# Waiting for the low half of x on the first gate and up product of each expert tile

**Trace summary.** The page is one execution under the profiler, slowest core; times in us unless marked ns, Lnnn a source line. Parts: engine busy times, 40 slices in busy tenths (PEclk is TensorE's granted clock), DMA queues, the critical chain, the costliest instruction groups (busy, mean ns, idle before and its releaser), DMA issues.

```text
span 607.9 us, 18533 instructions
## 1 busy us (share of the span) xinstructions
PE 575.1 (95%) x5887; PEld 466.1 (77%) x5887; DVE 479.1 (79%) x1454; ACT 413.0 (68%) x1060; POOL 387.7 (64%) x419
## 2 busy tenths in 40 slices
PE   8889899999999999999999999998899999999991
PEld 3558679888898898888888889876677777777770
DVE  4657788878878688798877776687688899999993
ACT  4876876878768778787686775832266666666661
POOL 1146768879888888878787877776300355555563
PEclk9998999999999999999999999989999999999996
DMA  7826333243243332423222020011444578877853
GB/s 227 295 80 174 92 111 122 80 132 116 92 135 79 114 115 62 148 83 129 90 87 86 14 87 24 32 45 63 146 128 135 175 222 237 235 238 233 243 179 112
DMA packets 55681, 78.99 MB, mean 130 GB/s; under 512 B 7202, under 2 KB 46370, under 8 KB 55588
## 3 DMA queue, kind: packets, MB, share of 16 engines
q1 hardware_dynamic: 37300, 48.56, 26.4%
q0 software_dynamic: 6912, 18.88, 10.2%
q10 hardware_dynamic: 11376, 10.36, 4.9%
HBM read 44.48 MB, written 33.29 MB: 128 GB/s over the span
## 4 chain that ended last, share of the span: by engine, by line
PE 78%; issue 7%; POOL 6%; DVE 4%; ACT 3%; DMA 1%; POOLq 0%; DVEq 0%; ACTq 0%
PE ps L832 12%; PE ps L705 9%; PE ps L597 7%; PE ps L632 6%; PE ps L528 5%; PE ps L727 5%; PE ps L855 4%; PE ps L652 3%; PE ps L585 3%; PE ps L636 3%; PE ps L844 3%; PE ps L821 3%; POOL kv_lo L1577 2%; PE ps L568 2%; PE ps L558 2%
## 5 line engine op out<-in xcount | busy, mean ns | idle before, releaser
L1577 POOL TENSOR_TENSOR kv_lo<-kv,kv_hi 128x512 f16<-128x512 f32 x64 | 80.9, 1265 | 30.2 <-ACT kv_hi L972 29.5
L1643 POOL DMA_INDIRECT toeplitz_lo<-y_slots,slots x44 | 42.5, 965 | 81.0 <-DMA y_slots<-kv 61.6
L832 PE MATMUL ps<-w_gate_up_hi,toeplitz_hi 128*128 x316 | 84.0, 314 | 1.4 <-DVE toeplitz_hi L1482 1.1
L1565 POOL TENSOR_TENSOR kv<-ctx_t_sb,v_t 128x512 f32<-128x512 f32 x60 | 64.9, 1090 | 16.0 <-ACT v_t L962 15.9
L1609 POOL DMA_INDIRECT x_slots<-x_norm,slots x60 | 65.0, 1084 | 15.1 <-issue 14.3
L942 ACT ACTIVATE probs<-ps,row_neg_max 128x128 f32<-128x128 f32 x256 | 71.5, 391 | 0.3 <-DVE row_neg_max L1150 0.3
L597 PEld LDWEIGHTS ps<-v_ones,probs_t 128*128 128x128 f32 x512 | 62.2, 192 | 2.2
L597 PE MATMUL ps<-v_ones,probs_t 128*128 128x17 f32 x512 | 60.7, 256 | 0.0
L1537 POOL TENSOR_TENSOR ln_rstd<-ln_var,minus_half 128x1 f32<-128x1 f32 x48 | 30.3, 632 | 43.1 <-DVE ln_var L1105 43.1
L632 PE MATMUL ps<-kv_hi,toeplitz_hi 128*128 128x128 f16 x256 | 56.7, 221 | 1.3 <-POOL kv_lo L1577 0.7
L632 PE MATMUL ps<-kv_hi,toeplitz_lo 128*128 128x128 f16 x256 | 56.6, 221 | 0.0
(11 more groups left out here) (238 smaller groups left out, 2058.0 us busy)
## 6 DMA issues: line engine op xcount, KB each, us to landing
stage<-in_w_units SPq DMA_DIRECT2D x36, 512.0 KB, 3.7
x_slots<-zeros SPq DMA_DIRECT2D x15, 512.0 KB
toeplitz_hi<-x_slots SPq DMA_DIRECT2D x40, 128.0 KB, 2.8
y_slots<-stage ACTq DMA_DIRECT2D x40, 128.0 KB
y_slots<-kv ACTq DMA_DIRECT2D x39, 128.0 KB
kv_hi<-x_slots SPq DMA_DIRECT2D x20, 128.0 KB
x_slots<-zeros SPq DMA_DIRECT2D x1, 2432.0 KB
kv_lo<-x_slots SPq DMA_DIRECT2D x19, 128.0 KB
```

The lines of the kernel that those rows point to most:

```text
L832: last = nc.tensor.matmul(psum[2 + t % 2][:, 0:2 * INTER], bxT[a][t % 2][:, kc, :], egu[b][:, bass.ds(e, 1), kc, :].rearrange("p a n -> p ...
L1565: nc.gpsimd.tensor_tensor(kv[g % 2][:], cs.broadcast_to([P, SIDE, SIDE, SIDE]), vs.broadcast_to([P, SIDE, SIDE, SIDE]), ALU.mult).then_inc ...
L1577: nc.gpsimd.tensor_tensor(flat(kvh[1][g % 2]), kv[g % 2][:].rearrange("p h j i -> p (h j i)"), flat(kvh[0][g % 2]), ALU.subtract).then_inc ...
L1643: pool.indirect_dma_start(out=yg[n][j], out_offset=None, in_=ybuf[0:(last_tile(row, j) + 1) * P], in_offset=bass.IndirectOffsetOnAxis(ap=s ...
```

**Timings so far.**

- three runs: 607.63, 609.69, 611.21 us
- the profiled execution: span: 607.9 us
- the profiled execution: own time: not listed apart from its span
- busy PE / PEld / DVE: 575.1 / 466.1 / 479.1 us
- busy ACT / POOL: 413.0 / 387.7 us
- mean granted TensorE clock: 0.987 of full speed
- chain that ended last, by engine: PE 78%, issue 7%, POOL 6%, DVE 4%, ACT 3%, DMA 1%
- L832 (gate and up), share of that chain: 12%

**Reference program.**

```python
x = x + attention(layernorm(x))            # 16 heads of 16, rope, causal
x = x + gated_conv(layernorm(x), ctx)      # per-group Toeplitz products, skip
x = x + ffn(layernorm(x))

def ffn(x):                                # x: 2048 x 256
    topk_w, topk_idx = top_k(softmax(x @ gate_w.T), 4)
    topk_w = topk_w / topk_w.sum(-1)       # combine: one column per expert
    shared = silu_mul(x @ shared_gate_up.T, 704) @ shared_down.T
    shared = shared * sigmoid(x @ shared_gate_vec.T)
    for w_gu, w_d, cw in 16 experts:
        acc += silu_mul(x @ w_gu.T, 176) @ w_d.T * cw[:, None]
    return shared + acc
```

**Modification.** In gate_up the wait of TensorE for the low half of x is no longer an instruction ahead of the others; it is put on the first multiplication of the tile, with the same count. The diff also replaces the rules that gave each engine's order of pieces in the first part (ORDER, DRAIN, PREPARE, LOAD and the pieces inserted by hand) by lists, TURNS, in which the order is written out, and reads them by turns().

```diff
             def gate_up(t):
                 if t < 2:
                     emptied(2 + t)
-                t_xlo.wait(pe, t)
                 t_inner.wait(pe, t - 2)
                 e = experts[t]
                 for kc in range(KC):
                     for a, b, first, end in products(kc == 0, kc == KC - 1):
                         last = nc.tensor.matmul(psum[2 + t % 2][:, 0:2 * INTER], bxT[a][t % 2][:, kc, :],
                                                 egu[b][:, bass.ds(e, 1), kc, :].rearrange("p a n -> p (a n)"),
                                                 start=first, stop=end)
+                        if kc == 0 and first:
+                            last.wait_op(t_xlo.sem, t + 1, "sem-ge")
                 last.then_inc(t_gu.sem, 1)
...
-            for s in range(DRAIN_FROM):
-                for name, behind in ORDER["PE"]:
-                    if 0 <= s - behind < NB:
-                        pieces[name](s - behind)
-                    if (s, name) in first_rows:
-                        keep_busy(*first_rows[(s, name)])
-            for name, row in DRAIN["PE"]:
+            for name, row in turns("PE"):
+                if name in ("idle7", "idle0"):
+                    keep_busy(row, int(name[-1]))
+                    continue
                 pieces[name](row)
                 if (name, row) in table_after:
                     table_after[name, row]()
...
+def turns(engine):
+    return [(t.split(":")[0], int(t.split(":")[1])) for t in TURNS[engine].split()]
```

More of the change, by code:

```diff
@@ L48 @@
 RING = 3
-ORDER = {n: [(p.split(":")[0], int(p.split(":")[1])) for p in pieces.split()] for n, pieces in {
[10 rows of a table removed]
-}.items()}
-DEPTH = 8
-PREPARE = {(2,4): (2,), (2,14): (3,), (2,24): (4,), (3,6): (5,), (3,10): (6,), (3,16): (7,), (3,20): (8,),
[4 rows of a table removed]
-PREPARE_LO = {(2,9): (2,), (2,15): (3,), (2,30): (4,), (2,40): (5,), (3,30): (6,7), (3,42): (8,),
[4 rows of a table removed]
-LOAD = {(1,2): (3,4), (2,2): (5,6,7,8), (3,2): (9,10,11,12), (4,2): (13,14,15,16), (5,2): (17,18), (6,2): (19,20),
-    (7,2): (21,22,23), (8,2): (24,25), (9,2): (26,27), (10,2): (28,29), (11,2): (30,31), (12,2): (32,33,34),
-    (13,2): (35,),}
+TURNS = {
[31 rows of a table added]
+    "ACT":
[31 rows of a table added]
+    "DVE":
[51 rows of a table added]
+    "POOL":
[26 rows of a table added]
+}
 PSUM_ORDER = (
@@ L99, in wait @@
             eng.wait_ge(self.sem, row * self.per + (self.per if k is None else k))
-DRAIN_FROM = NB + 1
-DRAIN = {n: [(p.split(":")[0], int(p.split(":")[1])) for p in pieces.split()] for n, pieces in {
[21 rows of a table removed]
-}.items()}
 LATE_BANKS = (
@@ L471, in _ @@
             load_unit(2)
-            pieces = {"load_x": load_x, "load_ctx": load_ctx, "store_shared": store_shared}
+            pieces = {"x": load_x, "c": load_ctx, "acc": store_shared, "zero": clear, "unit": load_unit}
             sp.wait_ge(s_filled, 3)
[L474 to L483, removed]
+            for name, n in turns("SP"):
+                pieces[name](n)
             conv_ready.wait(sp, NB - 1)
@@ L775, in keep_busy @@
                     nc.tensor.matmul(psum[bank_free][:], zero[:, 0:P], zero, start=True, stop=True, skip_group_check=True)
-            first_rows = {(0, "t1"): (18, 7), (1, "qk"): (8, 7), (1, "t1"): (12, 7), (2, "sc23"): (3, 0), (2, "at3"): (5, 0),
-                          (2, "t1"): (4, 0), (2, "wo"): (8, 0)}
             pe.wait_ge(s_filled, 3)
@@ L1037, in _, with bias_hi, route_hi @@
                 pieces |= {f"th{c}": shared_tanh(c), f"hh{c}": inner_split(c)}
[L1038 to L1041, removed]
-                    nc.scalar.activation(brow[:], stage[:, RING - 1, :], ACT.Copy, scale=WS).then_inc(s_const_hi, 1)
-                    split_unit(1)
-                if s == 3:
-                    act.wait_ge(s_late, NLATE)
-                    nc.scalar.activation(wr[0][:], wr_f[:], ACT.Copy, scale=WS).then_inc(s_const_hi, 1)
-                for n, (name, behind) in enumerate(ORDER["ACT"]):
-                    for u in PREPARE.get((s, n), ()):
-                        split_unit(u)
-                    if 0 <= s - behind < NB:
-                        pieces[name](s - behind)
-            for name, row in DRAIN["ACT"]:
+            def bias_hi(_):
+                act.wait_ge(s_bias, 32)
+                nc.scalar.activation(brow[:], stage[:, RING - 1, :], ACT.Copy, scale=WS).then_inc(s_const_hi, 1)
+            def route_hi(_):
+                act.wait_ge(s_late, NLATE)
+                nc.scalar.activation(wr[0][:], wr_f[:], ACT.Copy, scale=WS).then_inc(s_const_hi, 1)
+            pieces |= {"unit": split_unit, "bias": bias_hi, "route": route_hi}
+            for name, row in turns("ACT"):
                 pieces[name](row)
@@ L1410, in _ @@
                 pieces |= {f"s1{c}": shared_gate(c), f"s2{c}": shared_up(c), f"hl{c}": inner_split(c)}
-            for s in range(DRAIN_FROM):
-                if s == 1:
-                    lhs1(0)
-                    split_unit(0)
-                    dve.wait_ge(s_const_hi, 1)
-                    nc.vector.scalar_tensor_tensor(out=brow[32:33], in0=stage[32:33, RING - 1, :], scalar=WS, in1=brow[32:33],
-                                                   op0=ALU.mult, op1=ALU.subtract).then_inc(s_const_lo, 1)
-                    split_unit(1)
-                    dve.wait_ge(s_set, 12)
-                    dve.wait_ge(s_ident, 16)
-                    dve.wait_ge(s_const, NCONST)
-                    nc.vector.tensor_copy(id_h[:], id_sb[:]).then_inc(s_once, 1)
-                    nc.vector.tensor_copy(id_b[:], id_sb[:]).then_inc(s_once, 1)
-                    nc.vector.tensor_copy(causal_b[:], causal_sb).then_inc(s_once, 1)
-                if s == 3:
-                    dve.wait_ge(s_late, NLATE)
-                    nc.vector.tensor_scalar(skip_sb[:], skip_sb[:], WS, None, ALU.mult).then_inc(s_once, 1)
-                    dve.wait_ge(s_const_hi, 2)
-                    nc.vector.scalar_tensor_tensor(out=wr[1][:], in0=wr_f[:], scalar=WS, in1=wr[0][:], op0=ALU.mult,
-                                                   op1=ALU.subtract).then_inc(s_const_lo, 1)
-                for n, (name, behind) in enumerate(ORDER["DVE"]):
-                    for u in PREPARE_LO.get((s, n), ()):
-                        split_unit(u)
-                    if 0 <= s - behind < NB and (s, name) != (1, "lo1"):
-                        pieces[name](s - behind)
@@ L1436, in _, with bias_lo, copies @@
-            for name, row in DRAIN["DVE"]:
+            def bias_lo(_):
+                dve.wait_ge(s_const_hi, 1)
+                nc.vector.scalar_tensor_tensor(out=brow[32:33], in0=stage[32:33, RING - 1, :], scalar=WS, in1=brow[32:33],
+                                               op0=ALU.mult, op1=ALU.subtract).then_inc(s_const_lo, 1)
+            def copies(_):
+                dve.wait_ge(s_set, 12)
+                dve.wait_ge(s_ident, 16)
+                dve.wait_ge(s_const, NCONST)
+                nc.vector.tensor_copy(id_h[:], id_sb[:]).then_inc(s_once, 1)
+                nc.vector.tensor_copy(id_b[:], id_sb[:]).then_inc(s_once, 1)
+                nc.vector.tensor_copy(causal_b[:], causal_sb).then_inc(s_once, 1)
@@ new lines, in skip_scaled, with route_lo @@
+            def skip_scaled(_):
+                dve.wait_ge(s_late, NLATE)
+                nc.vector.tensor_scalar(skip_sb[:], skip_sb[:], WS, None, ALU.mult).then_inc(s_once, 1)
+            def route_lo(_):
+                dve.wait_ge(s_const_hi, 2)
+                nc.vector.scalar_tensor_tensor(out=wr[1][:], in0=wr_f[:], scalar=WS, in1=wr[0][:], op0=ALU.mult,
+                                               op1=ALU.subtract).then_inc(s_const_lo, 1)
+            pieces |= {"unit": split_unit, "bias": bias_lo, "copies": copies, "skip": skip_scaled, "route": route_lo}
@@ L1437, in _ @@
+            for name, row in turns("DVE"):
                 pieces[name](row)
@@ L1621, in _, with const_loaded, skip_ready @@
                 pieces |= {f"kv{g}": products_kv(g), f"kl{g}": split_kv(g), f"sct{g}": scatter(g)}
-            for s in range(DRAIN_FROM):
-                if s == 1:
-                    pool.wait_ge(s_const, NCONST)
-                if s == 3:
-                    pool.wait_ge(s_once, 4)
-                for name, behind in ORDER["POOL"]:
-                    if 0 <= s - behind < NB:
-                        pieces[name](s - behind)
-            for name, row in DRAIN["POOL"]:
+            def const_loaded(_):
+                pool.wait_ge(s_const, NCONST)
+            def skip_ready(_):
+                pool.wait_ge(s_once, 4)
+            pieces |= {"const": const_loaded, "skip": skip_ready}
+            for name, row in turns("POOL"):
                 pieces[name](row)
```

**Forecast.** TensorE's own sequence plus its stalls was taken to bound the tile phase. Of 39 x 0.13 = 5.1 us, 4.3 were counted because VectorE limits too: 609.7 - 4.3 = 605.4 us, range 603.0 to 609.2.

**Effect.** Faster: a run takes 0.75% less time than it did.

| | before | after |
|---|---|---|
| median of six runs | 610.05 us | 605.03 us |
| six runs, lowest to highest | 607.63 to 611.21 us | 603.87 to 607.74 us |
| ratio of after to before, 95% interval | | 0.9925 [0.9901, 0.9950] |
| the profiled execution: span | 607.9 us | 602.1 us |
| the profiled execution: own time | | 603.87 us |

The time fell by 5.0 us, 0.75%. Here are the waits of the changed kernel from 440 to 590 us that bear on TensorE's gate and up and on the engine that feeds it (waiter, line, awaited; us in total, times, longest). Gate and up are L908 now, VectorE's low half of x is L1553, the weighted sum of the gathered rows is L1583.

A forecast was written before the change was run, and what follows sets the result against it.

The forecast's parts named there:

- The stall's price and number: At TensorE's gate and up, 39 "issue" stalls lose at most 0.13 us each, not 0.19; 5.1 us in all.
- VectorE as the limit: VectorE also needs 1.88 us per tile without a gap, so some tiles wait on it; 4.3 us counted of 5.1.
- Both now run ahead.: The wait for inner and the register instructions forming the weights' address run ahead during earlier products; only the multiplication waits.
- slower way out: Later products' register instructions stay behind a waiting first product; every tile pays 0.13 us, about 614.9 us; chance of slower 0.07.
- The short tiles: In the 1.88 us tiles nothing changes, since TensorE's queue had run ahead there already.
- The signal's own way: If most of the 0.33 us is the signal's way from VectorE to TensorE, nothing is gained; time near 609 us.

**Why the prediction was right in time, and where it missed.**

The change took 5.0 us off 610.05, ratio 0.9925 [0.9901, 0.9950]; 605.4 us was forecast and 605.03 measured.

**The main cause.** TensorE's wait for the low half of x held up the register instructions that form the address of the expert's weights. They started only when VectorE's signal had come, so gate and up began 0.33 us after it, which in about every second of the 79 tiles was later than TensorE was free. With the wait on the first product the register work runs while TensorE is at earlier products, and the weight load follows the signal by 0.05 us where it has to wait. The trace of the kernel before shows it directly: the first register instruction started 0.04 us after the low half, and the three of them took 0.29 us, 0.096 each, up to the weight load. Two runs confirm it. With the wait alone put back, the kernel took 610.18 us and had 39 stalls again. With all address register instructions taken out, two kernels, of which one was written with the wait in front, took 604.47 and 606.14 us without those stalls, with the wait on the weight load in both and 0.06 us from the signal to the load.

The Trainium skill, "Advanced Engine Details and Errata", section Sequencer Loop, says that an engine instruction is put into a queue and waits there for its semaphore, while a control instruction is executed by the sequencer's own code. The trace agrees on the control instruction: the one that carried the wait held up all behind it, and the weight load followed the signal by 0.33 us. It differs on the product. By that rule the register instructions behind a waiting product would run on, but in all 79 tiles of the changed kernel the next one started 0.05 us or more after the low half was there, so a waiting product held them up as well. What brought the gain is that the address work stands ahead of the wait.

**The stall's price and number.** The forecast took 39 stalls at 2.01 - 1.88 = 0.13 us, 5.1 us, and not the 0.19 us that each is given in the list of waits. That was right: the stretch from the first tile's last product to the last tile's went from 151.04 to 147.75 us although 1.72 us of a new stall lie in it, so the regular tiles gave back 3.29 + 1.72 = 5.0 us.

**VectorE as the limit: the step that missed.** The forecast said that VectorE, which needs 1.88 us per tile without a gap, would hold up some tiles and take 0.8 us back, a size for which it gave no working. The two engines did come level (VectorE was busy 19.66 of 20 us), but in the steady tiles VectorE held up none: they take 1.88 us, with the low half done about 0.1 us before TensorE comes to it. Seven waits for the low half are left, 2.9 us. Three of them are in tiles where VectorE also works out the slot weights, and such tiles took up to 2.13 us before as well. The largest two, 1.77 us, come from a gathered row that arrived late at VectorE and cost 1.72 us of tile time. With the wait put back the tiles at that place took 2.30 and 2.04 us, and without address registers 2.65 and 2.06 in one run and 2.48 in the other, so a late row is not peculiar to the faster kernel; whether less slack makes it worse was not tested. The net in this pair of profiles, 3.3 us, and the forecast's 4.3 both lie in the interval of the measured gain, 3.1 to 6.0 us. So the nearness of 605.4 to 605.03 is in part luck: a loss that nobody had forecast stood where another was expected.

**"Both now run ahead."** The forecast had the wait for inner and the register work run ahead of the low half once the wait was moved. They do, with less to spare than it took for granted: with seven register instructions more per tile ahead of the wait, the kernel took 627.47 us, 22 more than the changed kernel, although the low half had long come. The wait for inner had not been behind the signal in the kernel before either. The forecast's slower way out was that the register work for the later products stays behind a first product that waits. Its condition came true: that work never started before the signal, and in the tile that waited longest it began at 558.71, with the weight load. But the products still followed each other 0.15 to 0.16 us apart, as in any other tile, so the slowdown did not come.

**The short tiles.** The forecast said that there TensorE's queue had run ahead already. It had not: in the short tiles too the weight load came 0.33 us after the low half (524.68 to 525.01 in one of them). They lost nothing because TensorE was busy with the two transposes until then.

**The signal's own way** was the condition under which nothing would be gained. It measures 0.04 to 0.05 us, of the 0.33.

**What the profile shows beyond the change.** Of the 5.8 us between the two profiled spans, 2.65 were won before the tile phase, where the profile before has two windows with a granted clock of 0.94 and the one after has none. The instructions there are the same, so this is no effect of the change; the medians are the measure.

**What to carry to other kernels.**

Where an operand is addressed by register, put the wait for data on the instruction that uses it and not in front of the address work, and look in the trace at which instruction carries it: what stands between a wait and the first product is paid each time the signal is the last to come. Look for the sign of it in the trace: a constant lag between the end of the releasing instruction and the start of the released one (0.33 us here, against 0.05 for the bare signal), listed as "issue". And price a stall by the distance between repeating instructions, not by its own idle time.

**What was not expected of the hardware.**

- A register instruction takes 0.096 us of TensorE's instruction stream, one after the other: three between the signal and the weight load took 0.29 us, ten took 0.96. Seven more per tile cost 0.27 us per tile ahead of the wait and 0.38 behind it; a kernel that seems bound by its products can be near a limit set by instructions that no busy time shows.
- Unpacking the expert's number moved with its use: with fixed weights in gate and up alone it went in front of the down products and stalled those (tiles of 1.88 and 1.95 us, 608.56 us).
